# A feed-forward block on one core: down projection waits by low part, first tile's products among the last turned weights

## The diff under test

The down projection no longer waits for all three low parts of the hidden tile before its first matmul; it waits for each part ahead of the first product that reads it. The activations of the first tile are turned ahead of weight piece 14 instead of 18, and ScalarE's and VectorE's steps on them move with it. The first gate products of the first tile stand ahead of weight piece 20 and the first up products ahead of piece 21, with waits on the weight pieces and banks that they use; the wait for all gate and up weights moves to the third column cut.

```diff
--- before.py
+++ after.py
@@ -1394,7 +1394,8 @@
             TURNS = [(0, 4), (4, 4), (8, FT - 8)]
 
             FIRST = [Chunk(None, t) for t in range(2)]
-            X_AT = 18
+            X_AT = 14
+            GATE_AT = 20
             LN_OPS = 10
 
             def is_first(t):
@@ -1720,14 +1721,32 @@
                         pe.matmul(dst, lhs[0], rhs[1], start=False, stop=False)
                         return pe.matmul(dst, lhs[1], rhs[0], start=False, stop=last)
 
+                    def products(t, i, half):
+                        a, n = CUTS[i]
+                        ps, w, ready = ((gate_ps[GB(t, i)], w1[0], "gate_done"), (up_ps[GB(t, i)], w1[1], "up_done"))[half]
+                        for k in range(KT):
+                            op = three(ps[:, 0:n], [h[:, k, :] for h in hx], [v[:, k, a:a + n] for v in w], k == 0, k == KT - 1)
+                        op.then_inc(S[ready], 1)
+
+                    def first_products(half):
+
+                        t = FIRST[0]
+                        pe.wait_ge(S["x_lo"], 1)
+                        pe.wait_ge(w_lo, 2 * CUTS[0][1] // P)
+                        pe.wait_ge(late_out, 2)
+                        products(t, 0, half)
+
                     def up_gate(t, i):
-                        a, n = CUTS[i]
                         wait(pe, S["x_lo"], t.at(1, 1))
                         wait(pe, S["prod_done"], t.at(NC, i - 1))
-                        for half, (ps, w, ready) in enumerate(((gate_ps[GB(t, i)], w1[0], "gate_done"), (up_ps[GB(t, i)], w1[1], "up_done"))):
-                            for k in range(KT):
-                                op = three(ps[:, 0:n], [h[:, k, :] for h in hx], [v[:, k, a:a + n] for v in w], k == 0, k == KT - 1)
-                            op.then_inc(S[ready], 1)
+                        if opens(t) and i == 1:
+                            pe.wait_ge(w_lo, 2 * (CUTS[1][0] + CUTS[1][1]) // P)
+                            pe.wait_ge(late_out, TILES)
+                        if opens(t) and i == 2:
+                            pe.wait_ge(w_lo, UPPER)
+                        for half in range(2):
+                            if not (opens(t) and i == 0):
+                                products(t, i, half)
                             if opens(t):
                                 turn_weights(pe, UPPER + 4 * i + 2 * half)
                                 turn_weights(pe, UPPER + 4 * i + 2 * half + 1)
@@ -1768,9 +1787,11 @@
                         op.then_inc(S["x_turned"], 1)
 
                     def down(t):
-                        wait(pe, S["h_lo"], t.at(3, 3))
                         wait(pe, S["out_ready"], t.at(1))
                         for k in range(FT):
+                            for i, (a, _) in enumerate(TURNS):
+                                if k == a:
+                                    wait(pe, S["h_lo"], t.at(3, i + 1))
                             if closes(t.shift(1)) and k == FT - 5:
                                 end_turn(1)
                             op = three(down_ps[:, :], [h[:, k, :] for h in hh], [v[:, k, :] for v in w2], k == 0, k == FT - 1)
@@ -1797,9 +1818,8 @@
                             end_down()
                         elif exists_tile(before):
                             down(before)
-                    weights_tensor(pe, {X_AT: lambda: turn_x(FIRST[0])})
-                    pe.wait_ge(w_lo, UPPER)
-                    pe.wait_ge(late_out, TILES)
+                    weights_tensor(pe, {X_AT: lambda: turn_x(FIRST[0]), GATE_AT: lambda: first_products(0),
+                                        GATE_AT + 1: lambda: first_products(1)})
                     every_tile(pe, body)
```

## The computation

```python
gate = fp4_linear(x, w_gate)          # x: 8192 x 512, w_gate, w_up: 1408 x 512
y = fp4_linear(x, w_up)
h = silu(gate) * y
return fp4_linear(h, w_down)          # w_down: 512 x 1408
```

## Where the time went without the edit

| what | before |
|---|---|
| median time | 5159.74 us |
| the profiled execution's own time | 5163.48 us |
| its span | 5161.3 us |
| TensorE busy (matmul) | 4767.4 us, 92% |
| VectorE busy | 4794.1 us, 93% |
| ScalarE busy | 3336.1 us, 65% |
| GpSimd busy | 3831.4 us, 74% |
| clock granted to TensorE, mean | 0.975 |

### Profiler output for the unedited kernel

How to read it: one execution, slowest core, us unless ns; L and a number is a source line. 1 busy time by engine, 2 the same in 40 slices (tenths; PEclk the granted TensorE clock), 3 DMA queues, 4 the chain that set the end, 5 groups by cost and what they waited for, 6 DMA issues and landing times. The chain is left out here.

```text
span 5161.3 us, 67236 instructions
## 1 busy us (share of the span) xinstructions
PE 4767.4 (92%) x21964; PEld 3287.6 (64%) x21964; DVE 4794.1 (93%) x5476; ACT 3336.1 (65%) x7037; POOL 3831.4 (74%) x1722
## 2 busy tenths in 40 slices
PE   8799899998999999989899999968999999999999
PEld 3555555555555555555555555555888888888888
DVE  8999999999999999999999999997888888888887
ACT  3777877777777777787777877765444444444442
POOL 6999999999999999999999999994223222322221
PEclk9899999999999999999999999978999999999999
DMA  7555565555656656556556665553000110011000
GB/s 258 180 194 194 190 203 187 195 194 192 201 188 198 195 189 197 191 192 200 189 193 192 197 200 187 188 172 138 31 31 31 33 35 31 31 34 34 31 31 29
DMA packets 402675, 745.79 MB, mean 144 GB/s; under 512 B 44083, under 2 KB 44211, under 8 KB 402198
## 3 DMA queue, kind: packets, MB, share of 16 engines
q1 hardware_dynamic: 401590, 738.08, 43.8%
q0 software_dynamic: 736, 3.41, 0.2%
HBM read 698.05 MB, written 43.26 MB: 144 GB/s over the span
## 5 line engine op out<-in xcount | busy, mean ns | idle before, releaser
L712 POOL TENSOR_TENSOR slot<-du,b_row 128x1024 f32<-128x1024 f32 x1024 | 2394.5, 2371 | 2.9 <-DMA b_row<-b_c_rows 2.9
L1045 DVE TENSOR_TENSOR_SCAN decays<-decays,state,slot 128x512 f32<-128x512 f32 x1376 | 1687.1, 1271 | 61.2 <-POOL slot L712 54.8
L912 ACT ACTIVATE decays<-delta,rate 128x512 f32<-128x512 f32 x2048 | 1385.1, 687 | 49.1 <-DVE slot L993 0.7
L1106 PE MATMUL work_ps<-h_t,win 128*128 128x512 f32 x2048 | 978.4, 625 | 138.5 <-ACT delta L848 109.8
L1183 PEld LDWEIGHTS y_ps<-ident,slot 128*128 128x128 f32 x8192 | 946.5, 143 | 237.3 <-issue 177.8
L1183 PE MATMUL y_ps<-ident,slot 128*128 128x128 f32 x8192 | 1021.3, 277 | 41.7 <-POOL slot L719 29.1
L1568 POOL TENSOR_TENSOR hq<-hid,qinv 128x1408 f32<-128x1408 f32 x63 | 163.4, 2594 | 1018.5 <-DVE qinv L1594 1018.5
L1052 DVE TENSOR_TENSOR slot<-decays,c_row 128x512 f32<-128x512 f32 x1376 | 871.4, 674 | 3.3 <-DMA c_row<-b_c_rows 3.3
L719 POOL TENSOR_TENSOR slot<-slot,c_row 128x1024 f32<-128x1024 f32 x336 | 795.2, 2367 | 82.3 <-ACT state L901 80.2
L1045 DVE TENSOR_TENSOR_SCAN slot<-decays,state,slot 128x512 f32<-128x512 f32 x672 | 819.2, 1263 | 4.2 <-POOL slot L712 2.2
L1106 PEld LDWEIGHTS work_ps<-h_t,win 128*128 128x128 f32 x2048 | 392.7, 200 | 589.3 <-issue 491.8
(11 more groups left out here) (274 smaller groups left out, 7359.3 us busy)
## 6 DMA issues: line engine op xcount, KB each, us to landing
b_row<-b_c_rows SPq DMA_DIRECT2D x1024, 256.0 KB, 3.9
c_row<-b_c_rows SPq DMA_DIRECT2D x1024, 256.0 KB, 3.8
win<-in_w_in SPq DMA_DIRECT2D x256, 256.0 KB, 4.4
xt<-in_x SPq DMA_DIRECT2D x16, 1024.0 KB, 6.7
xr<-in_x SPq DMA_DIRECT2D x64, 256.0 KB, 4.3
x_after_mamba<-xr SPq DMA_DIRECT2D x64, 256.0 KB, 4.6
xa<-x_after_mamba SPq DMA_DIRECT2D x64, 256.0 KB, 3.0
xres<-x_after_mamba SPq DMA_DIRECT2D x64, 256.0 KB, 2.7
```

The lines of the kernel that those rows point to most:

```text
L712: pool.tensor_tensor(slot[:, u % SLOTS, :, :], du[:, p % 2, :, :], two(b_row[:, u % BC_RING, :]), ALU.mult).then_inc(S["ub_ready"], 1)
L912: act.activation(decay[u % 2][:, i, :], delta[:, p % 2, i, :], ACT.Exp, scale=rate[:, 2 * p + i, n:n + 1]).then_inc(S["decay_ready"], 1)
L1045: dve.tensor_tensor_scan(d if u in DVE_C else h, d, h, state[:, 2 * p + i, n:n + 1], ALU.mult, ALU.add).then_inc(S["scan_done"], 1)
L1106: op = pe.matmul(dst[:, :], win[:, i % WIN_RING, k, :], h_t[:, k, :], start=(k == 0), stop=(k == KT - 1))
```

## Expected

The prediction took VectorE, at its own 24.4 us a tile, as the limit after the change. Gains of 11 us (loop) and 2 us (handover), less 1 us, made 12 us: 5159.7 to 5147.5 us, range 5143.5 to 5152.5 us.

## On the chip

About level: a run takes 0.34% less time than it did.

The changed kernel takes 5141.87 us (median of seven runs, 5139.80 to 5143.34) against 5159.74 us before (seven runs on the same chip, 5157.70 to 5160.97). The difference is 17.9 us; the ratio is 0.9966, with a 95% interval of 0.9956 to 0.9977.

What follows compares the result with a forecast made beforehand.

Steps and rivals of the forecast that it cites:

- TensorE and VectorE pace each other, in alternate tiles: Steady loop: in one tile VectorE waits about 0.3 us for ScalarE, in the next TensorE about 0.3 us before its down projection.
- VectorE is the limit afterwards: Steady loop: with TensorE's stalls gone, VectorE runs through at 24.4 us a tile and can't go faster.
- VectorE runs through at its own 24.4 us a tile, 11 us in all: Steady loop: VectorE's own waiting ends, 11.4 us over 60 tiles, counted as 11 us of gain.
- 2 us at the handover, part of which the clock may take: Weight turning to first tile: first products fill TensorE's 2.02 us idle hole; net 2 us, part maybe lost to the clock.
- The four turnings of down weights that now stand together: Handover: these turnings wait about 1 us for their banks, set against the gain there.
- 1 us less for waits that stay: Taken off the sum of 11 and 2 us for waits that remain: 1 us.
- The way to the other side, that the shared bank would make VectorE wait as before and the first products delay the last weights: Loop and handover: VectorE still waits for turned activations, first products delay last weights by 3 us and more; near 5162 us.

## Review

### Why the forecast had the mechanism and missed the size

The kernel became 17.9 us faster (5159.74 to 5141.87 us, ratio 0.9966). The main cause is that the down projection no longer waits for all three low parts of the hidden tile, which opened a round of waits between TensorE and VectorE: 17.0 us of the gain lie in the steady loop, where a tile takes 24.27 us instead of 24.54, over 62 tiles. With the wait by low part alone the kernel was 17.0 us faster than before (5144.51 against 5161.55 us on one chip); with the new handover from weight turning to the first tile alone nothing could be told (5162.68 against 5161.55 us).

- **TensorE and VectorE pace each other, in alternate tiles: right.** Before, TensorE waited for VectorE's third low part of the hidden tile ahead of its down projection, in one tile of two (31 listed waits, 0.27 us on average; VectorE's were 28 of 0.41 us, more than the 0.3 us that the forecast read). It therefore turned the next activations late, ScalarE's high part of them was late, VectorE waited for that one tile on, and its low parts of the hidden tile were late once more. Each engine alone could do a tile in less than the 24.54 us that they took together, 24.23 and 24.27 us. Moving VectorE's low part of the activations behind a 1.6 us reduction, with TensorE's wait left as it was, gained 15.6 us: the loop can be opened at either end, and no single wait was the cost.

- **VectorE is the limit afterwards: right, by little.** In the changed kernel an operation that takes VectorE 0.12 us more a tile made the tile 0.12 us longer; a matmul of 0.23 us made it 0.19 us longer, so TensorE had about 0.04 us to spare. What sets the pace is VectorE's chain, though, and not its work alone: 2.7 us of each tile's 24.27 are a wait for GpSimd, which multiplies the hidden tile by the scales that VectorE sends it (165.1 us in 61 waits). The forecast took for granted that this pace can't be bettered, and no run tried that.

- **VectorE runs through at its own 24.4 us a tile, 11 us in all: this step failed.** It took the tile without a listed wait, 24.39 us, for VectorE's own pace, and the listed 11.4 us for all of its waiting. (The two don't agree: from 24.54 to 24.39 us over 62 tiles is 9.3 us.) The listed-free tile held a wait too: the low part of the activations started 0.58 us behind the product ahead of it, where it is 0.47 us when nothing is waited for. In the other tile of a pair it was 0.88 to 0.92 us. Against 0.47 that is about 0.11 and 0.43 us, 0.27 us a tile on average, and 62 times that is 17 us. VectorE's own pace was 24.27 us. The profile's list gave 11.4 us over 28 tiles, since it counts from the end of the operation ahead and leaves out what is shorter than its bound. The term was 17.0 us and not 11.

- **2 us at the handover, part of which the clock may take: too much.** At the handover 0.9 us are left. The four turnings of down weights that now stand together wait 0.63 us for their banks, where the forecast had about 1. The first gate products do start 2.6 us sooner, and up to VectorE's second product of tile 0 2.2 us are kept. Then 0.9 us go in TensorE's twelve up products of 384 columns. After the change TensorE was granted half its clock in the whole of that stretch (1.2 GHz; 0.32 us from start to start). In the kernel before its clock rose to 2.4 GHz in the middle of it (0.17 us). The two rows, each a stretch with the busy times of the engines, granted clock, DMA share and GB/s, after and before:

```profile
3583.20:3587.20 4.00, 4.00 (x15) 3.90 (x14) 0.85 (x2) 0.98 (x2) 0.00 (x0) 0.50 0.00 0
```

```profile
3587.90:3591.10 3.20, 3.20 (x15) 3.17 (x14) 0.83 (x2) 0.98 (x2) 0.00 (x0) 0.66 0.00 0
```

  In both kernels TensorE had stood idle 3.47 us shortly ahead of this stretch, for the low part of a down weight. A further 0.4 us went between there and tile 1's activations. TensorE's next two turnings of down weights still ran at half the clock after the change and took 1.39 us (3587.17 to 3588.56), against 0.76 us at the full clock before (3591.04 to 3591.80). No run tried what moves the clock here.

- **1 us less for waits that stay: not needed.** Of VectorE's waits for ScalarE one of 0.44 us is left, at the last tile's activations (5096.51 us), and the kernel before has the same one (5116.92 us).

- **The way to the other side, that the shared bank would make VectorE wait as before and the first products delay the last weights: didn't happen.** After the change TensorE does wait for that bank: its weight load stands idle 0.16 us and its matmul starts 0.04 to 0.05 us late (4342.35 to 4342.56 us, where 0.17 us is usual). ScalarE's high part ends at 4343.82 us and VectorE takes it up at 4343.86, on time and with nothing to spare. So the way over the bank, TensorE and ScalarE is as long as VectorE's own, within some hundredths of a us, and no run tells which of the two holds the tile at 24.27 us. Both begin with VectorE's work up to the hidden tile's first low part. The low part of the last gate and up weight did come 5.5 us later (34.7 against 29.2 us behind the first weight's), but apart from the 0.63 us above nothing of TensorE waited for it.

The range ended at 5143.5 us, 1.6 us above what was measured. The loop's term was 6 us too small, the handover's 1 us too large, and 1 us was taken off for nothing: together 6 us, the whole miss but for rounding (12 us off 5159.7 is 5147.7 and not the 5147.5 that was forecast).

The Trainium skill, Perfetto Trace Analysis, section Optimization Strategy, says that "Consistent bubbles" on the engine that should be saturated can mean that there isn't enough SBUF or PSUM for the next tile. The gaps here were as regular, 0.3 to 0.4 us in about every second tile, but they closed with the same buffers and banks, by a weaker wait or by a later step on the other engine (17.0 and 15.6 us).

### What to carry to other kernels

Where two engines both seem full and each waits a little for the other in alternate tiles, follow the round through both engines before pricing it: the gain is the tile's period less the slower engine's own period, and not either engine's listed waits. Take that own period from start to start, between operations that surely waited for nothing (0.47 us here from product to low part), because waits too short to be listed still count in every tile. Look too at what waits that pace itself contains, as the 2.7 us for GpSimd here: that is where to look next. Then ask that a wait covers only what the next instruction reads, and give the other engine something to do between what it produces and what it must wait for.

### What the runs showed that was not expected

- On VectorE a wait between two small operations is as dear as the operation. Two 128x88 TENSOR_SCALAR of 0.20 us started 0.12 us apart where the second waits for nothing, and 0.24 us apart where it waits for the first. With 128x512 TENSOR_TENSOR of 0.69 us it was 0.60 us (4341.13 to 4341.73) against 0.72 us (4339.80 to 4340.52, where the second waits for the first). The Trainium skill, VectorE: DVE Perf Modes, section The DRAIN you can't avoid, tells of eight copies that took 13.88 us with and without semaphores between them; here the two cases differ by 0.12 us in each of the two sizes, and the measurement decides.
- The two engines' own paces in this loop differ by about 0.04 us in 24.27, found by loading each of them: 0.12 us more on VectorE came through whole, 0.23 us on TensorE by 0.19.
- The granted clock fell to half for about 3 us in one early down projection, in the executions profiled with the new handover alone and with the low part moved, and in neither the kernel before nor the changed one. The tile behind it came 1.6 us late. A single trace can carry such a stretch, so a tile's period is better read from the steady tiles than from the whole loop.
